# A four-layer mixture-of-experts tower on eight cores: transposed ratios and more banks in the first attention's tail, the delta rule by the fourth power, up products three ahead, spare products in the stream

## The chip, the cores and the metric

The kernel runs on the 8 NeuronCores of one Trainium2 chip. Each core takes 8 of the 64 batch rows and computes all four layers for them; there is no exchange between cores. The metric is the device time of the slowest core, in microseconds.

## The reference, cut to what matters

```python
h = einsum('bg,egp->bep', x, weight * mask) + bias      # x (64, 5000), weight (16, 5000, 128): 16 tokens of 128 per row
h = h + L0_attn(layernorm(h))   # ctx_f: softmax(Qf*Kf)*Vf over 128 features
                                # ctx_t[i] = sum_j softmax_j(Qt[i]*Kt[j]) * Vt[j]: a 128 x 128 softmax per token
h = h + L0_ffn(layernorm(h))    # 8 experts 128 -> 512 -> 128, relu, a layernorm of each result, top 2 weigh
h = h + L1_attn(layernorm(h))   # linear attention + two slot memories, mixed by a softmax
h = h + L1_ffn(layernorm(h))    # 8 + 1 gated experts, hidden size 256
h = h + L2_attn(layernorm(h))   # mamba: h_t = dA_t*h_{t-1} + dBx_t over 16 steps, y = sum over 16 states + D*x; then attention
h = h + L2_ffn(layernorm(h))    # 10 experts + a 9-tap convolution, then a layernorm with gamma and beta
h = h + L3_attn(layernorm(h))   # delta rule, 8 heads of 64, 16 steps:
                                # mem = mem @ (a*I - e*kn kn^T) - e*(mem@kn - v) kn^T ;  y = mem @ q
h = h + L3_ffn(layernorm(h))    # 16 + 2 experts 128 -> 512 -> 128, gelu
```

The delta rule over 16 steps is solved at once: with M the strictly triangular matrix of one step's influence on a later one, M to the 16th is zero, and the sum of all its powers is a product of few factors.

## The kernel before, in words

Every core holds 128 rows (8 batch rows by 16 tokens) on 128 partitions. Everything is float32, which TensorE does in two passes: an `mm` of the code is two MATMUL records and two LDWEIGHTS records in the trace. All five engines run instruction lists written out by hand, in order; semaphores (`wait_ge`, `tell`) carry the dependences. There is no scheduler and no planner.

**The stream.** `tok_sp` loads the token weights in 52 pieces of 768 KB (the last one split in three), 13 pieces for each of 4 groups of 4 tokens, through 8 slots. VectorE multiplies each piece by the mask (L262), TensorE multiplies it by the inputs (`tok_pe`): 3 products 512 columns wide for a piece, with the chunks dealt to four groups of 32 partitions, so that the four partial sums must be gathered afterwards by a selection product (`tok_sel`). The attention of group g runs between the pieces of group g+1 (`a0_hidden_*`); that of the last group comes after the stream (`a0_pe`, `a0_act`, `a0_dve`), and is called the tail here: copy, gather, layernorm, projections, masked queries, four times a product of arguments, an exponential of 128 x 1024 on ScalarE (L490) and weighing, then picking of numerators and denominators, division, and h.

After the stream's loads one queue (SP's) brings, in this order, pack1 (1116 KB), the first six experts (512 KB each), pack2 (1005.5 KB), expert 6, and half of pack3 (2387 KB). `a1_prep_pe` needs pack2 and stands on TensorE ahead of the first layernorm's transpose (`ln_pe(1)`, L331).

**Expert layers.** Each expert is 4 up products (`up_pe`), an activation, and 4 down products (`down_pe`; 2 in the second layer). TensorE issues the up products two experts ahead of the down products in the first, second and last layer (`UPS`). Weights stand in 7 slots; the load of expert x waits for the down products of expert x-7 (`expert_load`).

**State space layer.** `a2_pool` weighs 3 of the 4 quarters of the states on GpSimd and adds the skip term D*x, VectorE weighs the fourth; TensorE sums the 16 states as 16 identity products for each half.

**Delta rule.** `square(x, lv)` applies M's power to the right sides and squares M itself, for two sets of heads, at three levels; a last product with the eighth power follows.

`keep_warm` issues products whose results nobody reads.

## Time and profile before

| | |
|---|---|
| median of 3 runs | 360.89 us (359.38 to 361.74) |
| the profiled execution | 362.4 us; span of its slowest core (7) 360.6 us, so 1.8 us lie around the span |
| spans of the 8 cores | 357.1, 358.7, 356.1, 359.2, 358.0, 353.3, 360.4, 360.6 us |
| PE busy, core 7 | 295.7 us (82%) |
| DVE busy | 215.8 us (60%) |
| ACT busy | 146.8 us (41%) |
| POOL busy | 29.8 us (8%) |
| HBM read | 76.38 MB |

The page cuts the span into 40 slices of 9 us. DMA is busy at 9 tenths in slices 2 to 15, and moves 299 to 351 GB/s there: this is the stream. In slices 19 to 40 PE shows 8 or 9 tenths in all but two. Idle time of an engine that is not the bottleneck costs nothing; what bounds a stretch is read in the chain that ended last and in the timelines. "PEclk" or "clock" is the granted TensorE clock as a share of 2.4 GHz: 0.50 is the lower level, 1.2 GHz.

### The profile page before, as it was taken

What the parts mean: (1) busy time and instruction counts of PE and PEld (TensorE: products, weight loads), DVE (VectorE), ACT (ScalarE), POOL (GpSimd) and SP (SyncE); (2) the same over time, 40 slices, a digit from 0 to 9 for tenths busy, and PEclk for the clock granted to TensorE, in tenths of its full rate; (3) what the DMA queues carried; (4) which work ended last, traced back from release to release, by engine and by line L of the source; (5) the groups of instructions that cost most, each with busy time, mean ns of one, the idle gap of its engine ahead of it and who ended that gap; (6) DMA issues with size and microseconds to landing.
All of it is one profiled execution on the core that took longest, in us unless ns stands there. A gap on an engine that the chain in (4) does not pass through costs nothing.

```text
span 360.6 us, 5611 instructions; the slowest of 8 cores (353.3 to 360.6 us)
## 1 busy us (share of the span) xinstructions
PE 295.7 (82%) x2091; PEld 205.8 (57%) x2091; DVE 215.8 (60%) x459; ACT 146.8 (41%) x411; POOL 29.8 (8%) x58
## 2 busy tenths in 40 slices
PE   0445776787695798898988899999999889989997
PEld 0000022223232224568977796588989669889996
DVE  0354778877987885435677655944887572244111
ACT  2000001511521341336645446915794573365552
POOL 2000000000000000005620131720000000000000
PEclk9999579998999899899999999999999999999887
DMA  7999999999999999982730299910069200007760
GB/s 187 318 348 333 350 329 348 345 316 341 339 351 330 347 339 299 342 302 67 205 103 3 55 271 327 331 49 2 4 200 276 107 0 2 0 2 230 232 181 9
DMA packets 16014, 76.82 MB, mean 213 GB/s; under 512 B 1777, under 2 KB 2289, under 8 KB 15346
## 3 DMA queue, kind: packets, MB, share of 16 engines
q1 hardware_dynamic: 15986, 76.45, 65.4%
q8 instruction: 17, 0.28, 0.3%
q14 instruction: 11, 0.09, 0.1%
HBM read 76.38 MB, written 0.07 MB: 212 GB/s over the span
## 4 chain that ended last, share of the span: by engine, by line
PE 50%; DMA 26%; DVE 13%; ACT 5%; issue 3%; POOL 2%; SPq 0%; DVEq 0%; ACTq 0%; POOLq 0%
PE banks L181 49%; DMA big<-tok_w 26%; DVE big L262 5%; POOL big L1286 2%; ACT weights L490 1%; ACT hid L733 1%; DVE stat L301 1%; SPq L226 0%; DVE big L1356 0%; PE banks L331 0%; DVE xN L309 0%; DVE hid L758 0%; DVE big L1374 0%; POOL big L1295 0%; DVE xT L314 0%
## 5 line engine op out<-in xcount | busy, mean ns | idle before, releaser
L262 DVE TENSOR_TENSOR big<-big,weights 128x1536 f32<-128x1536 f32 (+1 forms) x54 | 91.0, 1698 | 38.8 <-DMA big<-tok_w 38.2
L181 PE MATMUL banks<-big,side 128*32 128x512 f32 (+1 forms) x330 | 68.3, 704 | 46.6 <-DVE big L262 46.4
L181 PE MATMUL banks<-weights 128*128 128x128 f32 (+5 forms) x536 | 70.0, 350 | 3.2 <-ACT weights L490 2.7
L181 PEld LDWEIGHTS banks<-weights 128*128 128x128 f32 (+2 forms) x536 | 49.1, 163 | 29.5 <-issue 24.4
L181 PEld LDWEIGHTS banks<-big,side 128*32 128x32 f32 x330 | 10.4, 116 | 83.8 <-DVE big L262 69.4
L181 PE MATMUL banks<-wslot,hid 128*128 128x128 f32 x280 | 39.1, 287 | 0.5 <-DVE zN L772 0.5
L181 PEld LDWEIGHTS banks<-wslot,hid 128*128 128x128 f32 x280 | 36.1, 203 | 0.9 <-ACT big L744 0.6
L181 PE MATMUL banks<-xT,wslot 128*128 128x128 f32 x240 | 33.8, 288 | 1.6 <-DVE hid L758 0.7
L181 PEld LDWEIGHTS banks<-xT,wslot 128*128 128x128 f32 x240 | 30.6, 201 | 2.7 <-DVE hid L758 1.2
L181 PE MATMUL banks<-big 128*128 128x128 f32 (+4 forms) x166 | 28.0, 327 | 2.1 <-DVE big L1791 0.7
L465 ACT ACTIVATE weights<-banks 128x512 f32<-128x512 f32 x4 | 2.4, 597 | 62.3 <-PE banks L181 62.3
L181 PEld LDWEIGHTS banks<-big 128*128 128x128 f32 (+2 forms) x166 | 21.9, 184 | 7.9 <-issue 4.3
L772 DVE SCALAR_TENSOR_TENSOR hN<-banks,gate,hN 128x128 f32<-128x128 f32 x27 | 9.5, 351 | 28.1 <-PE banks L181 27.9
L740 ACT ACTIVATE hid<-banks,weights 128x128 f32<-128x128 f32 x72 | 20.3, 366 | 12.1 <-PE banks L181 12.1
L490 ACT ACTIVATE weights<-banks 128x1024 f32<-128x1024 f32 x16 | 16.0, 1023 | 16.8 <-PE banks L181 16.8
L851 POOL TENSOR_TENSOR big<-weights,xN 128x1024 f32<-128x1024 f32 x1 | 2.3, 2347 | 159.0 <-DVE xN L309 159.0
L297 ACT ACTIVATE stat<-stat,eps 128x1 f32<-128x1 f32 (+1 forms) x11 | 3.2, 293 | 29.6 <-DVE stat L302 29.6
L181 PE MATMUL banks<-big,weights 128*128 128x128 f32 (+4 forms) x96 | 13.0, 282 | 0.5 <-POOL big L1289 0.2
L181 PEld LDWEIGHTS banks<-big,weights 128*128 128x128 f32 (+4 forms) x96 | 11.1, 177 | 2.7 <-issue 0.9
L740 ACT ACTIVATE big<-banks,weights 128x128 f32<-128x128 f32 x40 | 11.3, 364 | 3.2 <-PE banks L181 3.2
L763 DVE SCALAR_TENSOR_TENSOR hid<-banks,nb,big 128x128 f32<-128x128 f32 x40 | 11.3, 345 | 1.2 <-ACT big L744 1.0
L733 ACT ACTIVATE hid<-banks,weights 128x128 f32<-128x128 f32 x32 | 9.1, 372 | 5.4 <-PE banks L181 5.2
(361 smaller groups left out, 357.7 us busy)
## 6 DMA issues: line engine op xcount, KB each, us to landing
big<-tok_w SPq DMA_DIRECT2D x51, 768.0 KB, 15.3
wslot<-ffn SPq DMA_DIRECT2D x31, 512.0 KB, 5.0
wslot<-ffn SPq DMA_DIRECT2D x8, 384.0 KB, 4.5
side<-ffn SPq DMA_DIRECT2D x5, 512.0 KB, 4.6
weights<-pack SPq DMA_DIRECT2D x1, 2387.5 KB, 16.5
weights<-pack SPq DMA_DIRECT2D x1, 2387.0 KB, 23.7
weights<-pack SPq DMA_DIRECT2D x1, 2310.5 KB, 22.8
weights<-tok_m SPq DMA_DIRECT2D x1, 1728.0 KB, 15.8
```

The source lines that it names most:

```text
L181: return nc.tensor.matmul(o, l, r, start=start, stop=stop, skip_group_check=True, **kw)
L262: o.tell(V.tensor_tensor(w, w, m.unsqueeze(2).to_broadcast([128, n, ET, D]), ALU.mult), "tok_masked")
L297: o.step(A.activation(dst, var, ACT.Ln, bias=eps[:, 0:1]))
L301: o.step(V.bn_stats(st, src))
L465: o.tell(A.activation(tokh, bank(tok_bank(g)), ACT.Copy), "tok_half")
L490: o.tell(A.activation(Ex[cc % 2], PS[:, x * 1024:(x + 1) * 1024], ACT.Exp), "a0_exp")
L733: last = A.activation(hid_slot(x)[:, f * 128:(f + 1) * 128], up(x, f), ACT.Relu, bias=W("f0_b1", 4 * e + f, 4 * e + f + 1))
L740: last = A.activation(dst[:, f * 128:(f + 1) * 128], up(x, f), func, bias=W(name, 4 * e + f, 4 * e + f + 1), scale=-1.0 if k == 2 else 1.0)
L763: last = V.scalar_tensor_tensor(out=hid_slot(x)[:, at], in0=up(x, f), scalar=nb2[:, 4 * e + f:4 * e + f + 1], in1=exp_slot(x)[:, at], op0= ...
L772: o.tell_step(V.scalar_tensor_tensor(out=sink, in0=result(x), scalar=g[:, e:e + 1], in1=sink, op0=ALU.mult, op1=ALU.add), "ffn_sum")
L851: o.tell(Q.tensor_tensor(xb[:, :, :], W("f0_b2").rearrange("p (e d) -> p e d", d=D), xN[:, :].unsqueeze(1).to_broadcast([128, 8, D]), ALU. ...
L1286: return Q.tensor_tensor(quarter(dB[c], q), quarter(dA[c], q), quarter(Cs, q), ALU.mult)
```

## The change

1. **Stream.** Each token of a piece goes to its own 32 partitions: 12 products of 128 columns for a piece in place of 3 of 512. The layernorm's statistics can then be read straight from the bank, with the bias and the remainder rows added by a product (`spread`, `base`). Four matmul records, two spare products, follow most pieces from the 13th on.
2. **Tail.** The row's copy, gather product and addition leave the path. K is projected ahead of Q. The arguments get a third pair of banks and the exponentials four buffers, so that no exponential waits for a weighing product. Numerators and denominators are picked transposed, 32 columns each. h is summed in a bank by two products and read there by the layernorm; the old wait on h and its 11 spare products are gone.
3. **Loads.** pack0 loses 480 columns (240 KB); the 192 KB of `natf` come right after the stream's last piece, 64 KB more in pack1.
4. **Expert layers.** Up products run three ahead in the first and last one, with one bank for each expert. In the second one the third expert's VectorE unit moves ahead of the gates.
5. **State space layer.** The skip term of the second half and the sum of one of its quarters move to VectorE.
6. **Third expert layer.** The last layernorm is two instructions, one of them ahead of the wait for the deviation, in place of three behind it.
7. **Delta rule.** Two squarings by a transposed copy, then the fourth power is applied three times.

```diff
-                    j = (c0 + k) % 4
-                    last = mm(PS[32 * j:32 * j + 32, tok_bank(g) * 512:tok_bank(g) * 512 + 512], tokx[:, c0 + k, :],
-                              big(s * SLOT + k * ET * D, ET * D), c0 + k < 4, c0 + k >= GC - 4, tile_position=(0, 32 * j))
+                    for el in range(ET):
+                        last = mm(PS[32 * el:32 * el + 32, tok_bank(g) * 512:tok_bank(g) * 512 + D], tokx[:, c0 + k, :],
+                                  big(s * SLOT + k * ET * D + el * D, D), c0 + k == 0, c0 + k == GC - 1, tile_position=(0, 32 * el))
...
+                if u >= 12 and u - first_piece[g] < (8 if g == GROUPS - 1 else CHUNKS * GC):
+                    keep_warm(2, bank(0 if u - first_piece[g] < 2 else tok_bank(g + 1), 0, 128))
...
+            load(sp, natf[:, :], a["a0_natf"], "natf")
             load(sp, WP[1][:, :], a["pack1"], "pack1")
...
         def a0_pe(pe, o):
             g = GROUPS - 1
-            a0_pick_pe(pe, o, g - 1)
-            a0_turn_pe(pe, o, g)
-            a0_natb_pe(pe)
-            mm(bank(5, 0, 384), ones1[:, :], natb[:, 256:640], True, False)
-            keep_warm(2, bank(0, 0, 128))
+            keep_warm(3, bank(0, 0, 128))
             a0_xt_pe(pe, o, g)
+            keep_warm(1, bank(0, 0, 128))
             a0_proj_pe(pe, o, g)
             pe.wait_ge(*done("a0_xall", GROUPS))
-            o.tell(mm(bank(5, 0, 384), xT[:, :], W("a0_nat", 256, 640), False, True), "a0_f")
-            keep_warm(6, bank(4, 0, 128))
+            pe.wait_ge(*done("natf", 16))
+            o.tell(mm(bank(4, 0, 384), xT[:, :], natf[:, :], False, True), "a0_f")
+            a0_turn_pe(pe, o, g)
+            keep_warm(4, bank(0, 0, 128))
             a0_args_pe(pe, o, g, 0)
             a0_args_pe(pe, o, g, 1)
             a0_args_pe(pe, o, g, 2)
+            a0_args_pe(pe, o, g, 3)
             a0_weigh_pe(pe, o, g, 0)
-            a0_args_pe(pe, o, g, 3)
...
+            pe.wait_ge(*done("a0_ctx"))
+            mm(bank(5, 0, 128), W("ident"), hN[:, :], True, False)
+            pe.wait_ge(*done("a0_ratio", GROUPS))
+            o.tell(mm(bank(5, 0, 128), ratioT, W("ident"), False, True), "a0_h")
...
-        UPS = [2, 2, 3, 2]
+        UPS = [3, 2, 3, 3]
+        UP_BANKS = [4, 2, 3, 4]
...
+            dve.wait_ge(*done("a2_hc", 2))
+            o.step(V.tensor_reduce(y3, quarter(dB[1], 3).rearrange("p (s n) -> p n s", n=P), AX_X, ALU.add))
+            o.tell(V.scalar_tensor_tensor(out=y3, in0=half(xcv, 1), scalar=W("a2_d", 1, 2), in1=y3, op0=ALU.mult, op1=ALU.add),
+                   "a2_y3")
...
+            o.step(V.scalar_tensor_tensor(out=zt2, in0=zN[:, :], scalar=sm2[:, 6:7], in1=W("f2_g"), op0=ALU.subtract, op1=ALU.mult))
             dve.wait_ge(*done("f2_rstd"))
-            o.step(V.tensor_scalar(zt2, zN[:, :], sm2[:, 6:7], sm2[:, 0:1], ALU.subtract, ALU.mult))
-            o.step(V.tensor_tensor(zt2, zt2, W("f2_g"), ALU.mult))
-            o.tell_step(V.tensor_tensor(hN[:, :], hN[:, :], zt2, ALU.add), "h_ready")
+            o.tell_step(V.scalar_tensor_tensor(out=hN[:, :], in0=zt2, scalar=sm2[:, 0:1], in1=hN[:, :], op0=ALU.mult, op1=ALU.add),
+                        "h_ready")
...
+            def fourth(x, right):
+
+                for b in range(4):
+                    last = mm(bank(5 + x, b * 128, (b + 1) * 128), nu3[x][:, b, 0:128], tile(right[x], b))
+                o.tell(last, f"a3_p4{x}")
...
         @block.tensor
...
             a0_pe(pe, o)
-            keep_warm(11, bank(7, 384, 512))
-            pe.wait_ge(*done("h_ready", 1))
             a1_prep_pe(pe, o)
-            ln_pe(pe, o, 1, 2)
+            ln_pe(pe, o, 1, 4)
```

How the instructions stand on an engine, before and after. A row is a line of the kernel, an operation, out<-in and the shape of the moving operand; in the programs' names `weights` are the packs and the attention's scratch, `big` the large scratch, `wslot` and `side` expert weights, `hid` hidden activations, `xT` the layer's transposed input.

TensorE from the arguments of the last group to the first layernorm's transpose, before:

```order
L181 MATMUL banks<-weights 128x512 x6
L181 MATMUL banks<-weights 32x256 x4
L181 MATMUL banks<-weights 128x512 x2
L181 MATMUL banks<-weights 32x256 x12
L181 MATMUL banks<-weights 128x128 x2
L181 MATMUL banks<-weights 32x128 x4
L181 MATMUL banks<-weights 128x128 x11
L181 MATMUL banks<-weights 128x32
L181 MATMUL banks<-weights 128x128
L181 MATMUL banks<-weights 128x64
L181 MATMUL banks<-weights 128x128 x2
L331 MATMUL banks<-weights,xN 128x128
```

and now:

```order
L181 MATMUL banks<-weights 32x256 x8
L181 MATMUL banks<-big,weights 32x256 x8
L181 MATMUL banks<-weights 128x128 x2
L181 MATMUL banks<-weights 128x64 x2
L181 MATMUL banks<-weights 128x128 x2
L181 MATMUL banks<-hN,weights 128x128
L181 MATMUL banks<-weights 128x128
L181 MATMUL banks<-weights 128x32
L181 MATMUL banks<-weights 128x128
L181 MATMUL banks<-weights 128x64
L181 MATMUL banks<-weights 128x128 x4
L350 MATMUL banks<-weights,xN 128x128
```

The eight products 128x512 are the arguments, those 32x256 the weighing. Before, argument and weighing products alternate; now all arguments stand first. The picking is 2 products of 64 columns in place of 4 of 128. The three products of `a1_prep_pe` (128x32, 128x128, 128x64) come right behind the two that make h, with no wait on VectorE between; what they wait for is pack2.

TensorE in the delta rule, from the first set's second level on before:

```order
L181 MATMUL banks<-big 128x192 x4
L181 MATMUL banks<-big 128x128 x4
L181 MATMUL banks<-big 128x192 x4
L181 MATMUL banks<-big 128x128 x4
L181 MATMUL banks<-big 128x192 x4
L181 MATMUL banks<-big 128x128 x4
L181 MATMUL banks<-big 128x192 x8
L181 MATMUL banks<-big 128x128 x8
L181 MATMUL banks<-big 64x128 x8
L181 MATMUL banks<-weights,big 128x128 x4
```

and now, from the first level on:

```order
L181 MATMUL banks<-big 128x192 x4
L1709 MATMUL banks<-weights,big 128x128 x4
L181 MATMUL banks<-big 128x128 x4
L1727 MATMUL banks<-weights,big 128x128 x4
L181 MATMUL banks<-big 128x192 x8
L1727 MATMUL banks<-weights,big 128x128 x4
L181 MATMUL banks<-big 128x128 x4
L181 MATMUL banks<-big 128x192 x4
L181 MATMUL banks<-big 128x128 x24
L181 MATMUL banks<-big 64x128 x8
L181 MATMUL banks<-hN,weights 128x128
L181 MATMUL banks<-weights,big 128x128 x4
```

A `128x192` row is a power times power and right sides, x4 for one set. Before, four more products of 128 follow it at the first two levels; now two transposes (L1727) stand between them and the six applications of the fourth power are the x24.

TensorE at the start of the last expert layer, before:

```order
L181 MATMUL banks<-xT,side 128x128 x4
L181 MATMUL banks<-xT,wslot 128x128 x8
L181 MATMUL banks<-side,hid 128x128 x4
L181 MATMUL banks<-xT,wslot 128x128 x4
L181 MATMUL banks<-wslot,hid 128x128 x4
```

and now:

```order
L181 MATMUL banks<-xT,side 128x128 x4
L181 MATMUL banks<-xT,wslot 128x128 x12
L181 MATMUL banks<-side,hid 128x128 x4
L181 MATMUL banks<-xT,wslot 128x128 x4
L181 MATMUL banks<-wslot,hid 128x128 x4
```

Four experts' up products now stand ahead of the first down product, in place of three.

## Rows read from the trace of the kernel before

**Rows 1.** Spans and mean granted TensorE clocks of three cores.

```profile
core 3: 359.2 us, clock 0.962
...
core 4: 358.0 us, clock 0.957
...
core 7: 360.6 us, clock 0.951
```

**Rows 2.** Timeline of core 5, tail of the first attention: start, length, engine, operation, idle before.

```profile
134.79 3.61 PE L181 MATMUL banks<-big,side 128*32 128x512 f32 x42
...
140.76 0.29 DVE L301 BATCH_NORM_STATS2 stat<-hN 32x6 f32<-32x128 f32 x1
...
142.96 0.28 ACT L469 ACTIVATE weights<-banks 128x128 f32<-128x128 f32 x1 [1.14 <-PE banks L181]
...
146.59 1.24 PE L181 MATMUL banks<-weights 32*128 32x512 f32 x8 [0.17 <-DVE weights L522]
...
147.76 1.94 ACT L490 ACTIVATE weights<-banks 128x1024 f32<-128x1024 f32 x2 [2.58 <-PE banks L181]
...
154.25 0.38 ACT L495 ACTIVATE weights<-banks 128x256 f32<-128x256 f32 x1 [0.84 <-PE banks L181]
...
155.93 0.96 DVE L553 RECIPROCAL den<-banks 128x128 f32<-128x128 f32 x1 [5.03 <-PE banks L181]
...
157.57 0.30 DVE L301 BATCH_NORM_STATS2 stat<-hN 128x6 f32<-128x128 f32 x1
...
159.32 0.14 PEld L331 LDWEIGHTS banks<-weights,xN 128*128 128x128 f32 x1
```

**Rows 3.** Timeline of core 4: issue of pack2, and the transpose ahead of the first expert layer.

```profile
136.18 0.68 SPq L226 DMA_DIRECT2D weights<-pack  x1
...
163.99 0.14 PEld L331 LDWEIGHTS banks<-weights,xN 128*128 128x128 f32 x1
```

**Rows 4.** DMA issues of core 4: KB each, us from issue to landing.

```profile
weights<-pack SPq DMA_DIRECT2D x1, 1005.5 KB, 20.3
```

**Rows 5.** Windows of core 3: busy time of PE, PEld, DVE, ACT, POOL; granted clock; DMA share; GB/s.

```profile
150.00:158.00 8.00, 6.81 (x36) 1.86 (x40) 0.93 (x4) 3.86 (x6) 0.00 (x0) 0.58 1.02 346
```

**Rows 6.** Window of core 4, last expert layer, same columns.

```profile
340.00:355.00 15.00, 15.00 (x137) 15.00 (x136) 3.42 (x10) 9.12 (x32) 0.00 (x0) 1.00 0.47 158
```

**Rows 7.** Window of core 6, last expert layer, same columns.

```profile
340.00:355.00 15.00, 15.00 (x115) 15.00 (x114) 2.75 (x8) 8.07 (x30) 0.00 (x0) 0.81 0.48 140
```

**Rows 8.** Timeline of core 7 (as Rows 9 to 13), stream: one piece, and its last split pieces.

```profile
125.61 1.06 PE L181 MATMUL banks<-big,side 128*32 128x512 f32 x6 [2.25 <-DVE big L262]
...
139.40 0.43 PE L181 MATMUL banks<-big,side 128*32 128x128 f32 x8 [0.18 <-DVE big L262]
```

**Rows 9.** Timeline, first expert layer.

```profile
165.73 1.16 PE L181 MATMUL banks<-xT,wslot 128*128 128x128 f32 x8 [0.40 <-ACT hid L733]
...
177.47 0.29 DVE L836 TENSOR_TENSOR zb<-banks,big 128x128 f32<-128x128 f32 x1 [1.12 <-PE banks L181]
```

**Rows 10.** Timeline, second expert layer.

```profile
205.59 1.16 PE L181 MATMUL banks<-xT,wslot 128*128 128x128 f32 x8 [0.72 <-DVE hid L758]
```

**Rows 11.** Timeline, tail of the state space layer.

```profile
234.15 0.45 POOL L1289 TENSOR_TENSOR big<-big,xD 128x128 f32<-128x128 f32 x1
...
238.86 0.29 DVE L1381 TENSOR_TENSOR big<-banks,big 128x128 f32<-128x128 f32 x1 [2.31 <-PE banks L181]
```

**Rows 12.** The chain that ended last, end of the third expert layer: start, us, what.

```profile
279.50 0.30 DVE big L1535
```

**Rows 13.** Timeline, delta rule and start of the last expert layer.

```profile
296.61 2.43 PE L181 MATMUL banks<-big 128*128 128x192 f32 x16 [0.71 <-DVE big L1791]
...
317.24 0.29 DVE L301 BATCH_NORM_STATS2 stat<-hN 128x6 f32<-128x128 f32 x1
...
322.29 0.94 PE L181 MATMUL banks<-xT,wslot 128*128 128x128 f32 x6 [0.41 <-ACT hid L740]
```

**Rows 14.** Expert weights' DMAs of core 3 in the last expert layer.

```profile
DMA to landing us min/median/max: 4.8/5.3/6.5
```

389 lines of the change are left out of this document (236 added, 153 removed), and 2 rows, old and new, of the table LINES.

## The prediction

> **What bounds the kernel now.** I read the page first: PE is busy 82% of the span, and the chain that ended last lies half on PE, a quarter on the stream's DMAs. So there are two stretches. In the stream the DMAs are the limit, and nothing done on an engine there moves the end. After it one dependent path leads to the end, mostly at TensorE's pace; a term counts if it shortens that path.
>
> Then the cores. The slowest, core 7, is not slow where core 3 is [rows 1]. In the tail of the first attention core 3 runs at a clock of 0.58 for 8 us, partly at the lower level of 1.2 GHz [rows 5], while TensorE alternates short products with waits for ScalarE. In the last expert layer core 6 has 0.81 where core 4, on the same die, has 1.00 [rows 6, 7]; core 7 shows the same 0.81. Without that, core 3's 359.2 us would be the span. The profiled execution took 362.4 us, 1.8 more than its span and 1.5 more than the median of 360.89. I build the sum on core 4, which has the latest pack2 and the full clock at the end, since the new kernel will hang on pack2, as follows.
>
> **Stream.** A piece is 24 passes of 128 columns in place of 6 of 512. Eight such passes took 0.43 us, so 24 take 1.3 us where 6 wide ones took 1.06 [rows 8]; the four spare passes add 4 x 0.11 = 0.45 (0.11 is 15.00 us over 137 passes [rows 6]). That makes 1.75 us beside a DMA of 768 KB, 2.3 us at 340 GB/s: hidden, and at nothing. At the lower level it would be 3.5 us and not hidden, until the clock returns. VectorE's 1.7 us for a piece stays. The 240 KB that pack0 loses come off the stream: 0.7 us.
>
> **Tail**, from the row of the stream's last product to the transpose ahead of the expert layer, on core 5, which has the full clock throughout [rows 2]:
> - 138.40 to 140.76: copy, gather product and addition leave the path. 2.36 us become 0.1: 2.25 off.
> - 140.76 to 142.96: statistics, deviation, a scaled gather matrix and one product, 1.9 in place of 2.2: 0.3 off.
> - 142.96 to 146.59: eight projection passes (0.9), the 384 columns (0.8), the row product (0.25), four spare products (0.9) and the first copy (0.3) make about 3.3, in place of 3.63: 0.3 off. The masks on VectorE end earlier than that.
> - 146.59 to 154.25: 1.17 us to the first exponential as now, four back to back at 0.97 (two took 1.94), 0.85 for the last weighing. 5.9 in place of 7.66: 1.75 off.
> - 154.25 to 155.93: two narrow picking products in place of four wide: 1.1 in place of 1.68, 0.6 off.
> - 155.93 to 157.57: a division of 32 columns in place of 128 (0.96), one product, no addition: 1.2 in place of 1.64, 0.45 off.
>
> That is 5.65 us, with the stream 6.35. But it is not what arrives. On TensorE `a1_prep_pe` stands ahead of the transpose and waits for pack2, and the bytes queued ahead of pack2 are the same as before (240 KB less in pack0, 192 KB of natf and 64 KB in pack1 more), so that pack2 lands when it did: on core 4 at 136.18 + 20.3 = 156.5 [rows 3, 4]. Behind it come three products (0.7) and four spare ones (0.9): the transpose stands at 158.2, where it stood at 163.99 [rows 3]. Without pack2 it would have been 163.99 - 6.35 = 157.6, or earlier by what the lower clock had cost core 4. So **5.8 us** arrive, and TensorE stands idle up to 3 us just ahead of dense work. The 11 spare products that filled this place are gone.
>
> **What that idle time costs.** In the tail most cores fall to the lower level for some us, with more products in it than the new one has, and core 3 got back only after the dense spare products had begun [rows 5]. A pass doubles there, 0.11 to 0.22 us. If the first expert layer begins low and comes back after 4 us, 2 us are lost. Bounds: 0 (it stays high, as on core 5) to 4 (8 us low as on core 3, half of them lost). I take **2.0**, nearest to the dense case.
>
> **First expert layer.** TensorE waits 0.40 us for the third up products [rows 9]; three ahead fill that. The last up products no longer stand before expert 5's down products, so its result, read by VectorE at 177.47 [rows 9], comes up to 0.6 us sooner, and the beta sum leaves the end. VectorE and GpSimd then bound the end at 1.35 us for an expert. **0.7** off, bounds 0 and 1.2.
>
> **Second.** TensorE waits 0.72 us for VectorE's third unit [rows 10], which now stands ahead of the gates; the next unit waits for a sum instead and gives 0.2 back. **0.5** off, bounds 0 and 0.7.
>
> **State space layer.** GpSimd's skip of the second half (0.45 us at 234.15 [rows 11]) leaves; TensorE does one identity product behind the last quarter instead of sixteen more for two quarters. VectorE's reduction (0.7) and addition (0.3) end while GpSimd still weighs. The second half's gating at 238.86 [rows 11] moves up by **0.7**, bounds 0.2 and 0.9.
>
> **Third.** Two of three vector steps of 0.30 to 0.36 us leave the end [rows 12]: **0.65** off.
>
> **Delta rule.** From the first product at 296.61 to the layernorm at 317.24 are 20.6 us [rows 13]. Now, at 0.11 for a pass of 128 columns and 0.175 for one of 192 (16 passes took 2.43 [rows 13]): four squarings 4 x 1.4, three turns 1.35, two head products 1.8, six applications of the fourth power 6 x 0.89, two read-outs 1.8, the copy 0.75, the output 0.9, wakes 0.3: 17.8. The copies of one set lie beside the other set's products, and the layernorm reads the bank, which saves 0.3 more of this. **2.8** off, bounds 1.5 and 3.3.
>
> **Last expert layer.** The wait of 0.41 us at 322.29 [rows 13] is filled: 0.55 off with its wake. Against that, the load of expert x waits for the down products of x-7, and now only six groups of eight passes, 6 x 0.89 = 5.3 us, lie between those and its up products, where eight did. Landing took 4.8 to 6.5 us, median 5.3 [rows 14], and a wake at each end takes 0.2. About half of 11 loads are late by some tenths, each stall easing the two behind: 1.5 us. So **0.9 slower**, bounds 0.5 faster and 2.5 slower.
>
> **Sum.** Core 4: 358.0 - 5.8 = 352.2; minus 0.7, 0.5, 0.7, 0.65 and 2.8, plus 0.9: 347.7; plus 2.0 for the clock: 349.7; plus the 1.8 around the span: **351.5 us**. This is against a profiled execution 1.5 us above the median, but built on a core without the 0.81, whose own time would be 359.8; I leave it there.
>
> **Rivals.**
> - *Pack2 doesn't bind and the clock holds.* For it: core 5 kept the full clock through the tail, and the spare products keep TensorE busy up to it. Against it: the landing above. Without the 2.0, with the 0.9 turned to nothing: 348.6; with an earlier pack2 347. Chance 0.16.
> - *The 0.81 falls on a core that ends late.* A pass took 15.00/115 = 0.130 us there against 0.11 [rows 6, 7]; over some 30 of the layer's 36 us, 230 passes x 0.021 = 4.8 us. Before, it struck cores 6 and 7, which had left the tail early, so most of it was hidden behind core 3; after the change the cores stand closer together, with nothing to hide it. 355.5 to 356.3. Chance 0.25.
> - *The tail keeps its alternation at the lower level for longer than pack2 hides*, or the fourth power's chain of product, addition and copy opens gaps: half of the gain goes, 357.5 to 361. Chance 0.05.
> - *Slower: 0.81 over everything behind the stream.* The spare products make the load dense for a longer time, in all cores at once. Some 150 of the 190 us behind the stream go at TensorE's pace; at 0.130 for 0.11 they cost 28 us, and the time is about 380. It decides from about 50 us of such pace beyond what the forecast has. Against it: core 4 at 1.00 in the densest layer, beside core 6 at 0.81 [rows 6, 7], and 1.00 in core 7's expert layers before. Chance 0.04. The Trainium skill, page "TensorE: Matmul & The Clock Gate", section "Seeing it yourself", has a rule that speaks for this rival: a current limiter takes a whole die to 13/16 of the clock once three of its cores run dense products. By that rule core 4 should have had 0.81 beside core 6, and the trace shows 1.00, so it agrees on the level and not on the whole die.
>
> The forecast itself has 0.50. That the change doesn't do what it says has no place of its own: the rows of the instruction lists show every part.
>
> **Range and chances.** 346.5 to 356.3 takes in the forecast with its bounds, the first rival and the second. About 1% is what a measurement can tell here, so the line is at 357.3. Faster 0.91, same 0.05, slower 0.04.
>
> **What would show it.** TensorE's wait for pack2 in front of the transpose, 1 to 3 us; a clock of 0.5 in the first us of the first expert layer on some cores; four exponentials back to back; 17.8 us for the delta rule; waits for expert weights in the last layer. The prediction is wrong if the transpose stands much later than 158.2 on the slowest core, if the stream's pieces take longer than 2.6 us, or if the clock behind the stream is under 1.00 for tens of us.

## The result and the profile after

The changed kernel takes **357.75 us** (median of 8 runs, 356.49 to 374.83) where the kernel before took 361.12 beside it (8 runs). In some executions the cores of one die run at a lower clock and take longer; these, the one at 374.83 among them, are left out of every ratio. The ratio is 0.991, 95% interval 0.9885 to 0.9936: faster by 0.9%, 3.4 us, just short of the 1% that the prediction took as visible. It lies 6.3 us above the forecast of 351.5 and 1.5 us above the upper end of the range. The profiled execution took 356.49 us; its slowest core is now core 0 [rows 1]. Spans and clocks by core:

```profile
core 0: 354.6 us, clock 0.961
...
core 4: 354.5 us, clock 0.937
...
core 7: 350.2 us, clock 0.981
```

To see where the time went, the span is cut at rows that both kernels have: E, the end of the last product of the stream, and the seven rows in which VectorE normalises for a layernorm. Mean of the eight cores, us (in brackets the lowest and highest):

| stretch | before | after | forecast of the difference |
|---|---|---|---|
| start to E | 140.2 (138.4 to 141.7) | 145.9 (144.5 to 147.5) | -0.7 |
| E to first layernorm, core with full clock | 20.35 | 14.89 | -5.65 |
| the same, mean of all cores | 22.05 | 15.6 | |
| first expert layer | 22.72 | 22.25 | -0.7 |
| attention behind it | 13.91 | 13.91 | 0 |
| second expert layer | 17.19 | 16.49 | -0.5 |
| state space layer | 29.77 | 29.33 | -0.7 |
| third expert layer | 36.18 | 35.53 | -0.65 |
| delta rule | 37.03 | 35.12 | -2.8 |
| last expert layer | 37.75 (two cores at 0.81: 42.15) | 38.0 (37.4 to 38.7) | +0.9 |

The tail and the stages came much as forecast. **The stream didn't: its last product comes 5.7 us later instead of 0.7 earlier**, and that is the whole gain of the tail. At full clock the table sums to -5.5 + 5.7 - 0.5 - 0.7 - 0.4 - 0.65 - 1.9 + 0.3 = -3.7 us, where the medians differ by 3.4. On core 4, on which the prediction built its sum, the transpose ahead of the first expert layer stands at 164.1 us in both kernels, where 5.8 us less were forecast; its span went from 358.0 to 354.5 us by the stages behind alone.

The time is that of the slowest core. Six cores have 14.9 us from E to the first layernorm; the two others, 0 and 4, have 17.6 and 17.7, with a clock of 0.50 from 145 to 150 us and 0.59 from 150 to 155. These two have the longest spans (354.6 and 354.5 us, the others 350.2 to 353.2), so the lower clock costs the slowest core 2.8 us there.

**The tail**, core 1, which has the full clock there. Its last product of the stream ends at 145.36. The rows answer to [rows 2]:

```profile
145.43 0.30 DVE L313 BATCH_NORM_STATS2 stat<-banks 128x6 f32<-128x128 f32 x1 [1.48 <-PE banks L181]
...
147.42 0.28 ACT L512 ACTIVATE weights<-banks 128x128 f32<-128x128 f32 x1 [0.56 <-PE banks L181]
...
152.09 1.94 ACT L537 ACTIVATE weights<-banks 128x1024 f32<-128x1024 f32 x2 [1.58 <-PE banks L181]
153.91 1.95 ACT L537 ACTIVATE big<-banks 128x1024 f32<-128x1024 f32 x2
...
156.70 0.38 ACT L542 ACTIVATE weights<-banks 128x256 f32<-128x256 f32 x1 [0.56 <-PE banks L181]
...
157.83 0.36 DVE L578 RECIPROCAL rec<-banks 128x32 f32<-128x32 f32 x1 [0.79 <-PE banks L181]
...
159.06 0.30 DVE L313 BATCH_NORM_STATS2 stat<-banks 128x6 f32<-128x128 f32 x1 [0.65 <-PE banks L181]
```

The statistics start 0.07 us behind the last product (2.36 on core 5 before: 2.3 off); to the first copy 2.0 (2.2: 0.2 off); to the first exponential 4.67 (4.80: 0.1 off); four exponentials back to back and the weighing 4.61 (6.49: 1.9 off); picking 1.13 (1.68: 0.55 off); division to statistics 1.23 (1.64: 0.4 off). Together 5.46.

**The stream.** VectorE on core 5, from the last group's keys on. Ahead, the kernel before (lines of the same timeline as [rows 2]):

```profile
123.74 10.31 DVE L262 TENSOR_TENSOR big<-big,weights 128x1536 f32<-128x1536 f32 x6
134.35 3.56 DVE L262 TENSOR_TENSOR big<-big,weights 128x1536 f32<-128x1536 f32 x4 [0.31 <-DMA big<-tok_w]
140.43 0.30 DVE L500 TENSOR_TENSOR hN<-banks,weights 32x128 f32<-32x128 f32 x1 [2.51 <-PE banks L181]
```

and the changed kernel:

```profile
124.21 11.94 DVE L265 TENSOR_TENSOR big<-big,weights 128x1536 f32<-128x1536 f32 x7
139.09 0.36 DVE L578 RECIPROCAL rec<-banks 128x32 f32<-128x32 f32 x1 [2.94 <-PE banks L181]
139.48 0.19 DVE L579 TENSOR_TENSOR weights<-banks,rec 128x32 f32<-128x32 f32 x1
139.71 3.56 DVE L265 TENSOR_TENSOR big<-big,weights 128x1536 f32<-128x1536 f32 x4
145.51 0.30 DVE L313 BATCH_NORM_STATS2 stat<-banks 128x6 f32<-128x128 f32 x1 [2.25 <-PE banks L181]
```

The last four masks (3.56 us: the last whole piece and the three parts of the split one) waited 0.31 us for their transfer before. Now the division of group 2 (L578, hidden step 10) stands ahead of them and waits 2.94 us for TensorE, while their data land: on this core the whole piece has landed at 136.50 (134.33 before), and its mask starts at 139.71, 3.2 us behind its data. All eight cores show the division's wait, 2.1 to 5.1 us.

The 5.7 us of E divide at two rows, the landing and the mask of the last whole piece (means of the eight cores, us):

| kernel | last whole piece landed | its mask starts behind that | last mask's end to E | E |
|---|---|---|---|---|
| before | 136.1 | 0.02 | 0.5 | 140.2 |
| stages alone (experiment 6, the stream of before) | 136.9 | 0.02 | 0.5 | 141.0 |
| changed | 136.9 | 3.6 (1.9 to 5.6) | 1.8 | 145.9 |
| experiment 1 | 137.4 | 0.02 | 1.0 | 142.2 |
| experiment 2 | 137.4 | 3.1 (0.7 to 5.9) | 0.6 | 144.7 |

So of the 5.7 us, 0.8 are the transfer, 3.6 the mask held behind its data, and 1.3 what lies behind the last mask. TensorE's own list on core 7, in the third group's pieces, shows why it answers late (the last group repeats the pattern):

```profile
99.03 0.86 PE L181 MATMUL banks<-big,side 128*32 128x128 f32 x24
99.83 2.34 PE L181 MATMUL banks<-weights 32*128 32x512 f32 x16
102.09 0.86 PE L181 MATMUL banks<-big,side 128*32 128x128 f32 x24
102.89 2.34 PE L181 MATMUL banks<-weights 32*128 32x512 f32 x16
105.16 0.86 PE L181 MATMUL banks<-big,side 128*32 128x128 f32 x24
...
112.99 0.71 PE L181 MATMUL banks<-weights 128*128 128x128 f32 x4
113.64 0.86 PE L181 MATMUL banks<-big,side 128*32 128x128 f32 x24
```

From piece to piece are 3.07 us at two steps in a row with argument and weighing products (99.03 to 102.09 to 105.16; in the last group 127.55 to 130.62 to 133.68), where a piece is delivered every 2.3: 0.79 for the narrow products, 0.65 for the spares (112.99 to 113.64) and 1.6 for the attention. The chain that ended last says the same. Its longest pieces on core 7 before are transfers:

```profile
75.23 14.73 DMA big<-tok_w
...
98.50 14.42 DMA big<-tok_w
...
121.44 14.32 DMA big<-tok_w
```

and on core 5 after, from 84 us on, it goes over TensorE and not over a DMA any more:

```profile
84.22 31.30 PE banks L181 x404
...
126.02 13.04 PE banks L181 x212
...
139.09 0.37 DVE rec L578
...
139.71 1.77 DVE big L265
```

**Theory A**: TensorE, with the spare products, is late with group 2's rows, and VectorE, which works in order, carries that lateness into the last masks; TensorE's bias products at step 11 come on top. **Theory B**: the narrow and spare products slow the stream by themselves, wherever the division stands. **Theory C**: the last transfers land later; the table above leaves it 0.8 us of the 5.7. The Trainium skill, page "TensorE: Matmul & The Clock Gate", section "Architectural detail: the array is 16× 32×32, not 1× 128×128", says that ScalarE and VectorE take their instructions strictly first in, first out; the rows above agree: VectorE waits 2.94 us for TensorE until 139.09, while the next mask's data have been in place since 136.50.

### The profile page after: what moved, and what is told of

It is laid out like the page before. It is cut to its first block, busy times and chain, and to the rows that moved or that the text cites. A ratio compares the mean times of both kernels' runs of the same rounds, so it can differ in the third digit from the quotient of the medians.

```text
span 354.6 us, 7655 instructions; the slowest of 8 cores (350.2 to 354.6 us)
## 1 busy us (share of the span) xinstructions
PE 303.9 (86%) x3105; PEld 246.1 (69%) x3105; DVE 217.8 (61%) x465; ACT 145.6 (41%) x416; POOL 29.1 (8%) x57
## 4 chain that ended last, share of the span: by engine, by line
PE 62%; DMA 16%; DVE 13%; ACT 4%; issue 3%; SPq 1%; POOL 0%; DVEq 0%; ACTq 0%
PE banks L181 60%; DMA big<-tok_w 15%; DVE big L265 3%; DMA wslot<-ffn 2%; DVE big L1439 1%; SPq L228 1%; DVE stat L313 1%; ACT big L537 1%; PE banks L350 0%; DVE xN L328 0%; DVE big L1421 0%; DVE zst L902 0%; DVE xT L333 0%; DVE zb L901 0%; ACT hid L800 0%
## 5 line engine op out<-in xcount | busy, mean ns | idle before, releaser
L181 PE MATMUL banks<-weights 128*128 128x128 f32 (+5 forms) x616 | 90.5, 357 | 0.5 <-ACT weights L537 0.4
L181 PE MATMUL banks<-big,side 128*32 128x128 f32 x1248 | 55.6, 323 | 37.0 <-DVE big L265 37.0
L181 PEld LDWEIGHTS banks<-weights 128*128 128x128 f32 (+2 forms) x616 | 65.5, 187 | 25.2 <-issue 23.7
L181 PEld LDWEIGHTS banks<-big,side 128*32 128x32 f32 x1248 | 37.8, 127 | 49.5 <-DVE big L265 31.9
L309 ACT ACTIVATE stat<-stat,eps 128x1 f32<-128x1 f32 x11 | 3.2, 295 | 87.6 <-DVE stat L314 87.6
L800 ACT ACTIVATE hid<-banks,weights 128x128 f32<-128x128 f32 x72 | 20.0, 374 | 7.0 <-PE banks L181 7.0
L181 PE MATMUL banks<-big,weights 128*128 128x128 f32 (+5 forms) x104 | 13.4, 298 | 0.5 <-ACT big L537 0.2
L181 PEld LDWEIGHTS banks<-big,weights 128*128 128x128 f32 (+5 forms) x104 | 10.7, 165 | 3.3 <-issue 1.8
L181 PE MATMUL banks<-weights,big 128*128 128x128 f32 (+5 forms) x40 | 9.3, 349 | 1.5 <-DVE big L1122 1.1
L181 PE MATMUL banks<-xpad,weights 128*128 128x128 f32 x82 | 9.9, 275 | 0.5 <-ACT xpad L1534 0.5
```

The source lines that it names most:

```text
L181: return nc.tensor.matmul(o, l, r, start=start, stop=stop, skip_group_check=True, **kw)
L309: o.step(A.activation(dst, var, ACT.Ln, bias=eps[:, 0:1]))
L800: last = A.activation(dst[:, f * 128:(f + 1) * 128], up(x, f), func, bias=W(name, 4 * e + f, 4 * e + f + 1), scale=-1.0 if k == 2 else 1.0)
```

## The experiments

Each ratio is to the kernel before, timed beside it; medians of different experiments were not timed beside each other, so the ratios compare better. Two profiles of kernels with an identical stream differ by up to 1.2 us in the mean E (145.9 here and 144.7 in the run on the last layer below, 140.2 and 141.0 for the stream before), so smaller differences of E say nothing by themselves.

**1. The division and the bias products behind the last piece.**

```diff
-            elif i == 11 and g == GROUPS - 2:          # TensorE: a0_natb_pe, 384 columns
+            elif i == 14 and g == GROUPS - 2:
-            elif i == (10 if g == GROUPS - 2 else 11): # VectorE: a0_ratio_dve
+            elif i == (14 if g == GROUPS - 2 else 11):
```

> The changed kernel with two steps of group 2's attention moved behind the last piece of the stream: VectorE's division (a0_ratio, from hidden step 10 to 14) and TensorE's bias products of the last group (from step 11 to 14). Theory A (VectorE works in order; its wait of 3.0 us for group 2's picked rows stands ahead of the last four pieces, and TensorE's 1.7 us of bias products stand ahead of the last 16 products): the stream's last product comes 3.5 to 4.5 us earlier, at about 141.7 instead of 145.9 us on the mean of the cores, the first layernorm 3 to 4 us earlier, the time about 354. Theory B (TensorE's narrow and spare products slow the stream): nothing changes by more than 0.5 us, 357.7. Theory C (the transfers of the last pieces land later): nothing either, and the masks wait for DMAs in place of the division.

Measured: 356.26 us, ratio 0.9834 (0.9795 to 0.9872). E is 142.2 in the mean, 140.6 to 142.5 on seven cores, 3.7 us earlier; the first layernorm is 2.3 us earlier. The last whole piece's mask starts 0.02 us behind its data on all eight cores. So the order did hold the stream, as A says; neither B nor C allows that. In time this is 1.5 us by the medians and 2.7 by the ratios, less than the 3.7 of E. E to the layernorm grew to 17.0 in the mean: at full clock it is 15.6 (core 3), since the bias products stand in it, and the other six cores, with a clock of 0.64 to 0.98 in some windows of 5 us between 140 and 155, have 17.0 to 18.1. And on two cores the event came that the prediction had forecast for the whole change. TensorE on core 2, ahead of the transpose and behind it, and then its windows (columns as in [rows 5]):

```profile
158.40 2.04 PE L181 MATMUL banks<-weights 128*128 128x32 f32 x14 [2.16 <-DMA weights<-pack]
160.23 0.42 PE L350 MATMUL banks<-weights,xN 128*128 128x128 f32 x1
...
161.61 6.25 PE L181 MATMUL banks<-xT,wslot 128*128 128x128 f32 x32
```

```profile
158.00:165.00 7.00, 6.06 (x33) 5.69 (x34) 1.65 (x10) 1.51 (x6) 3.40 (x7) 0.63 0.80 285
165.00:172.00 7.00, 7.00 (x57) 6.98 (x57) 2.72 (x12) 4.58 (x18) 1.56 (x3) 0.88 0.25 79
```

TensorE waits 2.16 us for pack2, its clock is 0.63 in the 7 us from 158.00 on, and the first expert layer takes 27.2 us there and 27.1 on core 3, where the six others have 22.25. The layer is counted from VectorE's layernorm row, so these 4.8 to 5.0 us hold the wait as well as the clock: the transpose stands 2.70 and 2.42 us behind that row instead of 0.47, that is 2.2 and 1.9 us of waiting, and from the transpose on 24.5 and 24.6 us pass instead of 21.8, 2.7 and 2.9 us of clock. Most of that is the row of 32 up products, 6.25 and 6.38 us long, against core 1 of the changed kernel:

```profile
160.72 0.33 PE L350 MATMUL banks<-weights,xN 128*128 128x128 f32 x1 [0.20 <-DVE xN L328]
...
161.80 3.82 PE L181 MATMUL banks<-xT,wslot 128*128 128x128 f32 x32
```

**2. Only the bias products behind the last piece.**

```diff
-            elif i == 11 and g == GROUPS - 2:          # TensorE
+            elif i == 14 and g == GROUPS - 2:
```

> The changed kernel with only TensorE's bias products of the last group moved behind the last piece (step 11 to 14); VectorE's division stays ahead of the last four masks. Theory A splits its two parts here: the division's 3.0 us stay, the last product comes only about 1.3 us earlier, and since the bias products then stand between it and the statistics' reader, the time gains 0 to 1 us: 357 to 357.7. If the bias products, not the division, held the stream, this gives all that the kernel with both moved gives.

Measured: 357.24 us, ratio 0.9857 (0.9816 to 0.9897); E 144.7 in the mean, 141.8 to 147.6. The wait of the division is there on all eight cores, 0.3 to 0.4 us on two, 1.8 to 3.1 on three, 4.8 to 5.4 on three; those three ran TensorE at 0.50 from 120 to 130 us. The last masks end at 144.1 us in the mean in this kernel and in the changed one alike, so what held them is the division. Behind them the bias products are worth what was forecast (1.3 us): from the last mask's end to E are 0.6 us instead of 1.8. At full clock the tail gives 0.5 of it back (15.4 us for 14.9). E by itself would not have told this, since 1.2 us is its scatter. That the wait varies from 0.3 to 5.4 us, and is longest where TensorE ran at 0.50 ahead of it, speaks for TensorE's lateness and against a fixed chain.

**3. No spare products in the stream.**

```diff
-                if u >= 12 and u - first_piece[g] < (8 if g == GROUPS - 1 else CHUNKS * GC):
-                    keep_warm(2, bank(0 if u - first_piece[g] < 2 else tok_bank(g + 1), 0, 128))
```

> The changed kernel without the spare products inside the stream (two behind each piece from the 13th on). Theory B (TensorE is what slows the stream): the last product comes 2 us or more earlier, the time is 355 to 356. Theory A: the last product moves by less than 0.7 us and the time stays within 1 us of 357.7, or gets worse by up to 2 us if the clock falls earlier in the tail.

Measured: 356.43 us, ratio 0.9863 (0.9792 to 0.9934); E 144.3. The division's wait is gone on seven cores (0.93 on the eighth), so the spares make it. But E hardly moves, since another price takes its place. Core 1: its window, TensorE, and VectorE behind the last mask:

```profile
140.00:145.00 5.00, 5.00 (x37) 3.47 (x37) 1.40 (x4) 0.38 (x2) 0.00 (x0) 0.50 0.95 302
```

```profile
139.60 2.92 PE L181 MATMUL banks<-natb,ones 1*128 1x128 f32 x8
142.46 1.51 PE L181 MATMUL banks<-big,side 128*32 128x128 f32 x24
```

```profile
144.03 0.30 DVE L311 BATCH_NORM_STATS2 stat<-banks 128x6 f32<-128x128 f32 x1 [3.47 <-PE banks L181]
```

The masks end at 140.6 and their last products only at 144.0: TensorE, with pauses ahead, is at the lower level (0.50; 1.00 on core 1 in the changed kernel), where the bias products take 2.9 us (1.6 to 1.7 at 1.00) and the products of the last masks 1.5. All eight cores stand under 0.60 in 140 to 145 us or 145 to 150, two in the changed kernel. The spares do buy the clock; A and B were both too simple here, and the expectation of less than 0.7 us in E under A was missed (1.6). In time no gain of the spares shows: the ratio without them is not above the changed kernel's 0.991.

**4. Twice as many.**

```diff
-                    keep_warm(2, bank(...))
+                    keep_warm(4, bank(...))
```

> The changed kernel with four spare products behind each of those pieces instead of two. TensorE's backlog theory (VectorE's wait for group 2's picked rows is TensorE being late with them, not a fixed length of that chain): the wait grows from 2.2 to 5.1 us by 1 to 3 us, the last product comes 1.5 to 4 us later and the time is 1 to 3 us more, about 359 to 360. If the wait is the fixed length of the chain of exponentials and weighings, neither moves by more than 0.5 us.

Measured: 363.66 us, ratio 1.0035 (0.9999 to 1.0071); E 150.8 in the mean. VectorE, core 5:

```profile
145.40 0.36 DVE L578 RECIPROCAL rec<-banks 128x32 f32<-128x32 f32 x1 [5.20 <-PE banks L181]
```

The wait is 4.7 to 5.2 us on every core, with TensorE at 1.00 and busy without a pause from 95 to 140 us on all of them. E and the time moved more than forecast (4.9 us of E where 1.5 to 4 was expected, 363.66 us where 359 to 360 was). An estimate says why: two more spares add 0.65 us to each piece, which makes 3.7 at the steps with 3.07 and 2.1 at the lightest ones (1.44 us apart with two spares, 112.20 to 113.64 on core 7), beside a transfer of 2.3; what the heavy steps run over is hardly made up.

**5. The same spares in the kernel before.**

```diff
+                if u >= 12 and u - first_piece[g] < (8 if g == GROUPS - 1 else CHUNKS * GC):
+                    keep_warm(2, bank(0 if u - first_piece[g] < 2 else tok_bank(g + 1), 0, 128))
```

> The kernel before with the same two spare products behind each piece from the 13th on. Its VectorE has no read of group 2's picked rows ahead of the last four pieces. Backlog theory with the order of VectorE: TensorE is busier but its lateness reaches no mask, the stream's last product moves by at most 1 us, and with fewer falls of the clock in the tail (0.50 to 0.68 on six cores before) the time is the same or up to 1.5 us less. If the spare products by themselves slow the stream, the last product comes 1.5 us later or more and the time is 362.5 or more.

Measured: 361.87 us, ratio 0.9995 (0.9962 to 1.0027); E 141.6, 1.4 over before and 0.5 over the other profile of that stream, where at most 1 us was expected. Here TensorE is busier than in the changed kernel (5.0 of 5 us on every core in each window from 100 to 125, where that has 3.0 to 5.0), and nearly nothing is lost, since no read of group 2's rows stands ahead of the last masks. B, as the whole cause, falls: it takes a late TensorE **and** a read of it in VectorE's list ahead of the last pieces. The products are the wide ones here; with the narrow ones, experiment 1 shows the same, as no mask is held there either.

**6. The stages alone.** The kernel before with the edits of the six stages behind the first layernorm (first expert layer without the copy of the residual from a bank).

```diff
-        UPS = [2, 2, 3, 2]
+        UPS = [3, 2, 3, 3]
+        UP_BANKS = [4, 2, 3, 4]
...
-        SQUARINGS = 3
...
```

> The kernel before, stream and tail unchanged, with only the edits of the six stages behind the first layernorm. By the stage times of the two traces (0.47, 0.70, 0.44, 0.65 and 1.91 us off, the last expert layer about even) this gives 4.0 us less than the kernel before, 357.1, that is, the same as the whole change within 1 us: then the stream and the tail together gave nothing. If the tail's 5.5 us had arrived after all and the stages gave less, it is 359 or more.

Measured: 358.85 us (357.1 was expected), ratio 0.990 (0.9863 to 0.9938), the same as the whole change's 0.991. The stage times are those of the changed kernel, to 0.05 us on nearly every core, except the first expert layer's 22.49 and the last one, which takes 37.5 to 39.4 us by core. So in the changed kernel stream and tail together gave nothing that the time shows; the intervals leave room for about 1.7 us either way, and the first layernorm comes 0.7 us earlier in the mean than in the kernel before.

**7. pack2 earlier.** Experiment 1, and pack2 loaded behind expert 2.

```diff
             for x in range(WSLOTS - 1):
+                if x == 3:
+                    load(sp, WP[2][:, :], a["pack2"], "pack2")
                 expert_load(sp, x)
-            load(sp, WP[2][:, :], a["pack2"], "pack2")
```

> The changed kernel with the two steps moved behind the last piece, and pack2 loaded behind expert 2's weights instead of behind expert 5's. With the steps moved alone, two of eight cores waited 2.0 to 2.2 us for pack2 ahead of the first layernorm's transpose and then ran the first expert layer partly at a clock of 0.50, 27.1 us in place of 22.3. If that wait lets the clock fall (pack2 theory), no core waits for pack2 now and all eight have 22.3 us there; those two cores end 5 us and more earlier, and the time is 1 to 2 us under that of the kernel with the steps moved alone, 354.5 to 355.5. If the clock falls there for another reason, some cores still show 27 us and the time stays at 356.3. Experts 3 to 5 land 3 us later, still ahead of their products.

Measured: 355.05 us, ratio 0.9816 (0.9779 to 0.9854). All eight cores have 22.24 to 22.26 us in the first expert layer, none waits for pack2: the pack2 theory holds for the 27 us. The first layernorm itself comes no earlier than in experiment 1 (159.2 us in the mean in both), since all eight cores now run the tail partly at a lower clock: 17.0 to 20.9 us from E to the layernorm. The median is 1.2 us under that of experiment 1; the intervals overlap, so the stage and not the time proves it.

**8. The bias products split.** Experiment 7, with those into banks 2 to 4 back at step 11 and only the one into bank 7 behind the last piece.

```diff
+            elif i == 11 and g == GROUPS - 2:
+                a0_natb_pe(pe, False)
+                mm(bank(4, 0, 384), ones1[:, :], natb[:, 256:640], True, False)
             elif i == 14 and g == GROUPS - 2:
                 pe.wait_ge(*done("a0_ratio", g + 1))
-                a0_natb_pe(pe)
-                mm(bank(4, 0, 384), ones1[:, :], natb[:, 256:640], True, False)
+                a0_natb7_pe(pe)
```

> As before it (steps moved, pack2 early), and in addition the last group's bias products split: those into banks 2, 3 and 4 stand at step 11 again, where the masks are ahead of TensorE, and only the one into bank 7, which the division has to read first, stands behind the last piece. The stretch from the stream's last product to the layernorm was 15.6 us at full clock with all of them behind the stream and 14.9 with none. Theory A: that stretch is about 15.0 at full clock, the last product stays where it is or moves back by up to 0.7 us where TensorE is the later one, and the time is 0.3 to 0.7 us less, about 354.5.

Measured: 354.83 us, ratio 0.9849 (0.9775 to 0.9923). E to the layernorm is 14.92 to 14.99 on six cores (17.0 at the least in experiment 7), E 142.5; the first layernorm comes at 157.8 in the mean, 1.4 earlier. On those six cores the clock stays at 1.00 from 140 us to the layernorm; it fell on all eight in experiment 7. So most of what the split gives is the clock. The time shows no gain: the median is 0.2 us lower where 0.3 to 0.7 was expected, the ratio higher, within the intervals.

**9. The hidden attention one to two pieces later as well.**

```diff
-            if i == 0:                 # VectorE: statistics
+            if i == 1:
...
-            elif i == 3:               # keys and queries
+            elif i == 5:
```

(and TensorE's steps 1, 2, 4 to 9 become 2, 3, 6 to 10, the division of the first two groups 12 in place of 11, and the spares change their bank one piece later.)

> As before it, and in addition the hidden attention of each finished group moved back by one to two pieces on both engines (statistics behind the next piece, projections read two pieces later, and so on), so that VectorE finds its operands ready. Theory A: VectorE's waits for TensorE inside the stream (1.3 to 3.3 us at the change of group, 0.6 to 3.3 for the keys) go, TensorE doesn't stand idle at the change of group, so that its clock doesn't fall at 110 to 130 us, and the last product comes at 138 to 140 us on every core, 1.5 to 3 us earlier than with the division moved alone: 352 to 353.5. If the transfers are the limit instead, the last product stays at 140.6 to 142.5 and nothing is gained.

Measured: no gain, and the forecast is missed. TensorE's pause at the change of group did go (4.6 to 5.0 of 5 us busy at 110 to 115, where experiment 8 has 2.3 to 5.0), but another came at 125 to 130 (2.7 to 4.3 on seven cores), three cores show 0.50 to 0.78 between 125 and 135, and E is 143.4. The tail, though, is at full clock on all eight cores (15.0 us). Of the four executions (354.65, 357.18, 370.09 and 371.01 us) two are left, too few for a ratio; the profile alone says that it isn't better.

**10. The last layer's up products two ahead.** The changed kernel with

```diff
-        UPS = [3, 2, 3, 3]
+        UPS = [3, 2, 3, 2]
```

> The changed kernel with the up products of the last expert layer two ahead again instead of three. Theory of the prediction (three ahead shortens the time for which a slot's load is covered, from eight groups of passes to six, and TensorE waits for weights): the last layer, now 37.4 to 39.6 us by core, takes 37.2 to 37.8 on every core, and the time is 0.5 to 1.0 us less than the changed kernel. Rival: the waits for weights come from the transfers themselves, and two ahead brings back the wait of 0.4 us for the hidden units: the same or 0.4 us more.

Measured: 355.28 us, ratio 0.9823 (0.9782 to 0.9865). The layer takes 37.1 us on all eight cores. By the medians this is 2.5 us less than the changed kernel, where the layer itself gives 0.9 in the mean and 1.6 on its slowest core; the rest is not explained. With three ahead it took 37.4 to 38.7, and up to 39.9 in the other kernels here. The waits of TensorE for DMAs in that layer, experiment 7, core 0 (39.86 us): 

```profile
PE banks L181 <- DMA wslot<-ffn: 1.3, 2, 0.8
PE banks L181 <- DMA side<-ffn: 0.5, 1, 0.5
```

With two ahead there is none, and no wait for the hidden units either. That two ahead takes 37.1 where the kernel before took 37.75 shows that the gain does not need the third expert ahead. What is left of the change in this layer, the four banks and where the residual comes from, was not tried apart.

This run also shows the wait for pack2 without the fall of the clock. On core 0:

```profile
156.93 1.83 PE L181 MATMUL banks<-weights 128*128 128x32 f32 x14 [1.52 <-DMA weights<-pack]
...
159.62 3.82 PE L181 MATMUL banks<-xT,wslot 128*128 128x128 f32 x32
```

The up products are as fast as on core 1 of the changed kernel, and the first expert layer is longer by the wait alone.

**11 and 12. All that helped, together.** Experiments 8 and 10 in one kernel; and the same without spares in the last group.

```diff
-                if u >= 12 and u - first_piece[g] < (8 if g == GROUPS - 1 else CHUNKS * GC):
+                if u >= 12 and g < GROUPS - 1:         # experiment 12 only
```

> The changed kernel with four edits: the division behind the last piece, the last group's bias products split (the one into bank 7 behind the last piece, the others at step 11), pack2 loaded behind expert 2, and the last layer's up products two ahead again. The two causes are in different stages and should add up: 2 to 3 us from the first three (354.8 against 361.3 before, in their own run) and 0.5 to 2 from the last (37.1 us in every core in place of 37.5 to 39.1). The time is about 353.3, the ratio to before 0.978, and the last layer 37.1 us on all eight cores. If the waits for weights of the last layer only moved into a stage ahead of it, the time is 354.8.

> As the one before, without spare products in the last group's pieces (they stay in the groups ahead). TensorE's backlog theory: with TensorE no longer late there, the last product comes 0.7 to 1.5 us earlier, at 140.5 to 141.5 on the cores whose clock stays at 1.00. The clock theory: TensorE now has pauses at 120 to 140 us, more cores show 0.50 to 0.80 in the tail, and what E gains the tail gives back, 14.9 becoming 16.5 to 17.5 on them: the time is the same or up to 1 us more.

Measured: 354.34 us, ratio 0.9813 (0.9763 to 0.9863), and 353.71 us, ratio 0.9781 (0.9733 to 0.9829). The forecast for experiment 11 was 353.3 and 0.978. Its tail is 14.92 to 14.97 on all cores and its last layer 37.08 to 37.16. On core 3 the last masks wait for their transfer again:

```profile
137.70 3.56 DVE L266 TENSOR_TENSOR big<-big,weights 128x1536 f32<-128x1536 f32 x4 [0.92 <-DMA big<-tok_w]
```

Without the last group's spares four cores have E at 141.1 to 141.6 with a tail of 14.96, but two cores fall to 0.50 at 140 to 150 and end 4 to 6 us later than the others, E 144.8 and 146.2. The two experiments are the same within their intervals. By the ratios both beat the kernel before by some 2%, and the changed kernel, whose interval starts at 0.9885, by about 1%.

## Why the prediction was wrong

**The step that failed is the stream.** It read: eight passes took 0.43 us, so 24 take 1.3, four spares add 0.45, 1.75 us beside a DMA of 2.3, "hidden, and at nothing". Both figures were off, the one too high (0.79) and the other too low (0.65), which in part cancels. What was missing is the attention's products of the finished group, which share TensorE's list: 1.6 us at each of two steps in a row with arguments and weighing. The sum for such a piece is 3.07, not 1.75, and that isn't hidden. In the kernel before it was 2.8 and 2.5 (127.67 to 130.46 to 132.94 on core 7), and the pieces behind made up for it; the spares took that slack. The prediction also said that VectorE's 1.7 us for a piece stay. They do, but not its waits: the diff moved the read of group 2's rows from the tail into the stream, and the prediction named neither this added wait nor what is queued behind it, the last four masks. The sign that the prediction named for being wrong, pieces over 2.6 us, is what the trace shows. Cost: 5.7 us later instead of 0.7 earlier, that is 6.4. Of the 5.7, 3.6 are the last whole piece's mask behind its data, and experiment 1, with division and bias products moved, brings this to 0.02; 1.3 lie behind the last mask, and experiment 2 brings these back by moving the bias products alone. The other 0.8 are the transfer.

**The 0.7 us for pack0's bytes** show in no run. The last whole piece lands at 136.9 us in the changed kernel, no earlier than the 136.1 and 136.9 of the two profiles with the old stream. No run tried this term by itself.

**The tail** at full clock was right in its sum (5.46 for 5.65), and term by term within 0.2.

**pack2 and the clock.** The wait for pack2 did not come into play in the changed kernel, since E was late. On core 4 the issue of pack2 and its landing, beside [rows 3, 4]:

```profile
138.25 0.65 SPq L228 DMA_DIRECT2D weights<-pack  x1
```

```profile
weights<-pack SPq DMA_DIRECT2D x1, 1005.5 KB, 19.3
```

It landed at 157.5, 1.0 later than forecast, and that core's layernorm was normalised only at 163.7. In experiment 1, where E was early, the wait was 2.0 and 2.2 us on two cores, as forecast (1 to 3), and the clock behind it cost 2.7 and 2.9 us there, where 2.0 with bounds of 0 and 4 was forecast. In experiment 10 a wait of 1.5 us cost no clock. So this mechanism was right where it came into play. In the changed kernel the clock cost 0.7 us in the mean, but 2.8 us on the slowest cores, and in the tail, not in the first expert layer: near the 2.0 in size, and by luck, since the place was another.

**The stages.** First expert layer 0.47 for 0.7, of which experiment 6 gives 0.23 to the edit in the layer itself. Second 0.70 for 0.5. State space layer 0.44 for 0.7: VectorE's reduction takes 1.04 us where the prediction had 0.7, so that TensorE now waits for it:

```profile
233.82 1.04 DVE L1443 TENSOR_REDUCE y<-big 128x128 f32<-128x512 f32 x1
234.89 0.35 DVE L1444 SCALAR_TENSOR_TENSOR y<-big,weights,y 128x128 f32<-128x128 f32 x1
235.30 0.30 PEld L181 LDWEIGHTS banks<-y,weights 128*128 128x128 f32 x2 [0.31 <-DVE y L1444]
```

Third expert layer 0.65, as forecast. Delta rule 1.91 for 2.8, core 1:

```profile
292.97 1.54 PE L181 MATMUL banks<-big 128*128 128x192 f32 x8 [0.71 <-DVE big L1889]
...
299.58 10.21 PE L181 MATMUL banks<-big 64*128 64x128 f32 x80
309.73 0.49 PE L181 MATMUL banks<-hN,weights 128*128 128x128 f32 x2
...
311.68 0.30 DVE L313 BATCH_NORM_STATS2 stat<-banks 128x6 f32<-128x128 f32 x1 [3.09 <-PE banks L181]
```

From the first product to the statistics 18.7 us, not 17.8. The missed term is the row of 80 passes: 8 at 0.175 and 72 at 0.11 are 9.3, and it took 10.15. What stands between the products of that row, the copies most likely, was not tried.

**Last expert layer**: the waits for weights came as forecast; the layer is 0.3 us slower for 0.9, up to 1.0 by core and 2.1 in later runs. Experiment 10 confirms the cause.

**Rivals and range.** The rival "pack2 doesn't bind and the clock holds" describes the tail of the changed kernel on six of eight cores (14.9 us), with E late; the two others are the slowest. The 0.81 showed on no core in the profiled execution. No rival had the stream's end moving later; the one on the slower side sat behind the stream. The range's upper side was set by cases that were each about the clock, and the stream, 140 of some 360 us, was taken as immovable.

## What to carry to other kernels

When TensorE is said to be hidden beside a transfer, add up everything that stands in its list for one period, background work too, and compare that with the period, step by step: what some steps run over must be made up by others before anything waits for the result. A read that is moved ahead in an in-order engine's list must be checked against what stands behind it: here 0.6 us of division, waiting for a late TensorE, held 3.6 us of masks, the first of them by 3.6 us behind its data, and moving it behind them gave that back. Spare products have a price where that sum has no slack: without them the clock fell, with two TensorE answered late, with four E came another 4.9 us later. In none of these kernels did they show a gain in time. And a stretch must be cut so that a wait and the clock behind it are counted apart: the 4.8 to 5.0 us of one stage had both in them.

## What the runs showed of the chip beyond that

- A product of 128 columns into one of four column groups, cycling through the groups, starts every 33 ns at the full clock (24 in 0.79 us). It is cheaper in a long row than the 54 ns of the short one of eight passes from which I had scaled [rows 8]. The Trainium skill, page "TensorEngine Tiling (Array Packing)", section "Key Properties", states that different tiles can run their loads and products in parallel; the row agrees in so far as a full-width product of the same columns takes 110 ns.
- The clock of a core can differ from that of its neighbours for 10 us in the same execution: in experiment 12 cores 0 and 6 were at 0.50 for 10 us, the six others at 1.00, with the same program. With the last group's spares, in experiment 11, all eight were at 1.00 there.
- Behind waits of 2.2 and 2.0 us for pack2 the granted clock was 0.63 and 0.55 from 158 to 165 us and 0.88 and 0.97 from 165 to 172, in dense work, and that cost 2.7 and 2.9 us (experiment 1, cores 2 and 3); behind one of 1.5 us it stayed up (experiment 10, core 0).
